# First messages' low parts moved from VectorE to TensorE and ScalarE, and a count of edges moved from VectorE to ScalarE's Sign

### What does this kernel compute?

```python
# x: (3125, 128) f32; src, dst: (103125,) int32, dst sorted; edge_index = stack([src, dst])
row, col = edge_index[0], edge_index[1]
def step(h):
    messages = h[col] @ W_msg.T + b_msg
    agg = segment_sum(messages, row, num_segments=3125)
    gi = agg @ W_ih.T + b_ih
    gh = h @ W_hh.T + b_hh
    i_r, i_z, i_n = split(gi, 3); h_r, h_z, h_n = split(gh, 3)
    r = sigmoid(i_r + h_r); z = sigmoid(i_z + h_z)
    n = tanh(i_n + r * h_n)
    return (1 - z) * n + z * h
h = maximum(layernorm(x), 0)
for _ in range(5): h = step(h)
out = x + h
```

### Which lines change?

The low part of a first message no longer comes from VectorE. The message's matmul leaves its PSUM group open; once ScalarE has written the high part as f16, TensorE multiplies it by minus the identity (a new f16 constant, `minus`) and adds it to the same bank, and ScalarE writes what is left, plus the bias, as the low part (`first_rest` at batches 17, 19 ... 29, `lo_of_first`). The check of the edges found no longer counts with four VectorE comparisons: ScalarE takes the sign of bound minus key over the same cells in four activations with an accumulated sum, at batches 30 to 32 (`sum_signs`), and TensorE sums the four columns over the partitions at batch 33 instead of one column at batch 28. The flag is formed after round 9 instead of round 8, and the DMAs that turn the first messages are issued ahead of other chunks than before. VectorE gets four memsets and three small operations at the start for the constants.

```diff
@@ -61,7 +61,7 @@
     CBANK = (4, 5)
 
     HELD = 1
-    H0_BEFORE = {2: (0, 1), 3: (2, 3), 4: (4, 5), 5: (6,)}
+    H0_BEFORE = {2: (0, 1), 3: (2, 3, 4), 4: (5, 6)}
     H0_AT = 16
     EARLY_AT = 4
     SLOT_AT = 21
@@ -76,11 +76,10 @@
     LAST = NQ - 1
     PER_BLOCK = NS * P + SW[0] + SW[1]
     KEYS_AFTER = {2: 1, 3: 2, 4: 3, 5: 4}
-    LO_AFTER = {5: (0, 1), 6: (2, 3), 7: (4, 5), 8: (6,)}
-    COUNT_AFTER, FLAG_AFTER = 6, 8
+    FLAG_AFTER = 9
     KEYS_AT = {4 * q + 3: g for q, g in KEYS_AFTER.items()}
     RELU_AT = {b: range(3 * b - 3, min(3 * b, NX)) for b in range(1, (NX + 2) // 3 + 1)}
-    W_AT, XT_AT, MSG_AT, NVAL_AT = 8, 8, 16, 28
+    W_AT, XT_AT, MSG_AT, SIGNS_AT, NVAL_AT = 8, 8, 16, 30, 33
     SUMS_FROM, LEAD, QUOTA = 36, 14, 2
     EARLY = 6
     HELD_MSGS = 5
@@ -152,7 +151,9 @@
         off_i = carve(NG, i32)
         start_i = carve(NG, i32)
         blk_f, cnt_a, off_f, cnt_b, start_f = (small[:, 5 * i:5 * i + 5] for i in range(5))
-        nlow, nhigh, ndiff, onecol, nval = (small[:, 25 + 5 * i:30 + 5 * i] for i in range(5))
+        nlow, nhigh, ndiff, onecol, _ = (small[:, 25 + 5 * i:30 + 5 * i] for i in range(5))
+        minus = carve(P // 2, f16)
+        signs, bias, minus_one = nhigh[:, 0:4], ndiff[:, 0:4], nlow[:, 0:1]
         assert take[0] < H0_AT * RS // 2
 
 
@@ -239,7 +240,9 @@
         msg_turned = [sem(f"msg_turned{j}") for j in range(NT)]
         h0_padded = sem("h0_padded")
         feat_padded = sem("feat_padded")
-        nval_ready = sem("nval_ready")
+        signs_summed = sem("signs_summed")
+        minus_ready = sem("minus_ready")
+        msg_rest = sem("msg_rest")
         nval_summed = sem("nval_summed")
         flag_ready = sem("flag_ready")
         onehots_ready = sem("onehots_ready")
@@ -474,11 +477,19 @@
             nc.vector.memset(xs[0:P, NX - 1, :], 0.0).then_inc(x_padded, 1)
             link(nc.vector.memset(small[:, :], 0.0))
             link(nc.vector.memset(onecol[:, :], 1.0))
+            link(nc.vector.memset(minus_one, -1.0))
+            link(nc.vector.memset(bias[:, 0:1], BLK - 0.5))
+            link(nc.vector.memset(bias[:, 1:2], -0.5))
+            link(nc.vector.memset(bias[:, 2:3], LOW1 - 0.5))
             v.wait_ge(smp_loaded, 16)
             nc.vector.tensor_copy(smp_f[0:1, :], smp_i[0:1, :]).then_inc(smp_conv, 1)
             v.wait_ge(consts, 5)
             link(nc.vector.tensor_copy(blk_f[0:BG, :], blk_i[0:BG, :]))
 
+            link(nc.vector.tensor_scalar(bias[0:BG, 3:4], blk_f[0:BG, NG - 1:NG], float(BLK * (NB - 1)), float(LOW1),
+                                         ALU.is_lt, op1=ALU.mult))
+            link(nc.vector.tensor_scalar(bias[0:BG, 3:4], bias[0:BG, 3:4], -0.5, None, ALU.add))
+            nc.vector.tensor_scalar(minus[:, :], ident[:, :], -1.0, None, ALU.mult).then_inc(minus_ready, 1)
             v.wait_ge(smp_spread, 1)
             def coarse(g0, g1):
 
@@ -575,24 +586,6 @@
             nc.vector.tensor_scalar(lnve, bnmv[:, :, 1], 1e-5, None, ALU.add).then_inc(ln_var, 1)
             copy_first_skey()
 
-            def count_found():
-
-                nc.vector.tensor_scalar(seg_f[0:BG], cl_f[0:BG], float(BLK), None, ALU.is_lt, op1=ALU.add,
-                                        accum_out=nlow[0:BG, 0:1]).then_inc(dv, 1)
-                nc.vector.tensor_scalar(sk_f[0:BG, :, 0:P], cl_f[0:BG, :, 0:P], 0.0, None, ALU.is_lt, op1=ALU.add,
-                                        accum_out=nhigh[0:BG, 0:1]).then_inc(dv, 1)
-                nc.vector.tensor_scalar(sk_f[0:BG, 0:NG - 1, P:CAP], cl_f[0:BG, 0:NG - 1, P:CAP], float(LOW1), None,
-                                        ALU.is_lt, op1=ALU.add, accum_out=nhigh[0:BG, 1:2]).then_inc(dv, 1)
-                nc.vector.tensor_scalar(ndiff[0:BG, 0:1], blk_f[0:BG, NG - 1:NG], float(BLK * (NB - 1)), float(LOW1),
-                                        ALU.is_lt, op1=ALU.mult).then_inc(dv, 1)
-                chain[0] += 4
-                v.wait_ge(dv, chain[0])
-                link(nc.vector.tensor_scalar(sk_f[0:BG, NG - 1, P:CAP], cl_f[0:BG, NG - 1, P:CAP], ndiff[0:BG, 0:1], None,
-                                             ALU.is_lt, op1=ALU.add, accum_out=nhigh[0:BG, 2:3]))
-                link(nc.vector.tensor_reduce(ndiff[0:BG, 1:2], nhigh[0:BG, 0:3], AX.X, ALU.add))
-                nc.vector.tensor_tensor(nval[0:BG, 0:1], nlow[0:BG, 0:1], ndiff[0:BG, 1:2], ALU.subtract
-                                        ).then_inc(nval_ready, 1)
-
             def compare(q, at, rows, width, key, low, last=False):
 
                 shape = [P, rows, width // 2, 2]
@@ -628,13 +621,9 @@
                     weight_scale()
                 if q in KEYS_AFTER:
                     edge_keys(KEYS_AFTER[q])
-                if q == COUNT_AFTER:
-                    count_found()
-                for j in LO_AFTER.get(q, ()):
-                    lo_part(j, j, init_bank[j], featT0)
                 if q == FLAG_AFTER:
                     v.wait_ge(nval_summed, 1)
-                    nc.vector.tensor_scalar(flag[0:1, 0:1], psX[0:1, 0:1], float(E), None, ALU.is_equal
+                    nc.vector.tensor_scalar(flag[0:1, 0:1], psX[0:1, 0:1], float(2 * E), None, ALU.is_equal
                                             ).then_inc(flag_ready, 1)
             v.wait_ge(flag_ready, 1)
             fast = v.value_load(flag[0:1, 0:1], min_val=0, max_val=1)
@@ -752,6 +741,22 @@
             act.wait_ge(ln_var, 1)
             nc.scalar.activation(lnsd, lnve, ACT.Sqrt).then_inc(ln_sd, 1)
 
+            def lo_of_first(j):
+
+                act.wait_ge(msg_rest, j + 1)
+                tile = featT0[j].rearrange("p (k a l) -> p k a l", a=2, l=P)
+                rows = ROWS[CHUNKS[j][0]]
+                nc.scalar.activation(tile[:, :, 1, 0:rows],
+                                     ps[:, init_bank[j], 0:WIDTH[j]].rearrange("p (k l) -> p k l", l=rows),
+                                     ACT.Identity, bias=bcol[:, 7:8]).then_inc(msg_lo, 1)
+
+            def sum_signs(i, cells):
+
+                nc.scalar.activation(seg_f[0:BG].rearrange("p g e -> p (g e)")[:, 0:cells.shape[1] * cells.shape[2]]
+                                     .rearrange("p (g e) -> p g e", e=cells.shape[2]), cells, ACT.Sign,
+                                     bias=bias[0:BG, i:i + 1], scale=-1.0, accum_out=signs[0:BG, i:i + 1]
+                                     ).then_inc(signs_summed, 1)
+
             def copy_keys(g):
 
                 act.wait_ge(keyT_ready, g + 1)
@@ -811,6 +816,19 @@
                 if MSG_AT <= b < MSG_AT + 2 * NT and b % 2 == 0:
                     j = (b - MSG_AT) // 2
                     hi_part(j, j, init_bank[j], featT0)
+                if MSG_AT < b <= MSG_AT + 2 * NT and (b - MSG_AT) % 2 == 1:
+                    lo_of_first((b - MSG_AT) // 2)
+                if b == SIGNS_AT:
+                    act.wait_ge(keys_ready, NG)
+                    sum_signs(0, cl_f[0:BG])
+                if b == SIGNS_AT + 1:
+                    act.wait_ge(signs_summed, 1)
+                    sum_signs(1, cl_f[0:BG, :, 0:P])
+                if b == SIGNS_AT + 2:
+                    act.wait_ge(signs_summed, 2)
+                    sum_signs(2, cl_f[0:BG, 0:NG - 1, P:CAP])
+                    act.wait_ge(signs_summed, 3)
+                    sum_signs(3, cl_f[0:BG, NG - 1:NG, P:CAP])
             act.wait_ge(flag_ready, 1)
             fast = act.value_load(flag[0:1, 0:1], min_val=0, max_val=1)
 
@@ -913,6 +931,7 @@
                 last.then_inc(xT_ready, 1)
 
             edge_key_transposes(0)
+            pe.wait_ge(minus_ready, 1)
 
             def count_blocks(b):
                 q = ROUND_OF[b]
@@ -931,17 +950,24 @@
                                                 start=(t == 0), stop=(t == NS - 1), skip_group_check=True)
                 last.then_inc(blocks_done, 1)
 
-            def feature_product(j, bank=6):
+            def feature_product(j, bank=6, final=True):
 
                 return nc.tensor.matmul(ps[:, bank, 0:WIDTH[j]], WmT[:, :], hT[:, TW * j:TW * j + WIDTH[j]],
-                                        start=True, stop=True)
+                                        start=True, stop=final, skip_group_check=not final)
 
             def first_messages(j):
                 pe.wait_ge(wT_copied, 4)
                 pe.wait_ge(h0_ready, j + 1)
                 if j >= 3:
                     pe.wait_ge(msg_lo, j - 2)
-                feature_product(j, init_bank[j]).then_inc(msg_done, 1)
+                feature_product(j, init_bank[j], final=False).then_inc(msg_done, 1)
+
+            def first_rest(j):
+                pe.wait_ge(msg_hi, j + 1)
+                rows = ROWS[CHUNKS[j][0]]
+                nc.tensor.matmul(ps[:, init_bank[j], 0:WIDTH[j]], minus[:, :],
+                                 featT0[j].rearrange("p (k a l) -> p k a l", a=2, l=P)[:, :, 0, 0:rows],
```

(12 more changed lines are left out.)

### What did one profiled run look like?

The page is one execution under the profiler, slowest core; times in us unless marked ns, Lnnn a source line. Parts: engine busy times, 40 slices in busy tenths (PEclk is TensorE's granted clock), DMA queues, the critical chain, the costliest instruction groups (busy, mean ns, idle before and its releaser), DMA issues.

```text
span 668.1 us, 8310 instructions
## 1 busy us (share of the span) xinstructions
PE 609.6 (91%) x3365; PEld 319.5 (48%) x3365; DVE 314.6 (47%) x505; ACT 216.3 (32%) x394; POOL 18.8 (3%) x36
## 2 busy tenths in 40 slices
PE   0277899999899999999999999999999999999994
PEld 0164565555554444444454444455444455444453
DVE  4999999999971660222242222223122223022224
ACT  0397466666554431111131111121111112111111
POOL 2440000000000000000000000000000000000000
PEclk9998599999999999999999999999999999999996
DMA  5146867787772121000031000031000013300001
GB/s 130 46 96 130 165 108 141 148 149 137 136 130 44 31 49 20 1 0 1 0 64 35 0 0 0 0 63 35 0 0 0 0 30 70 95 1 15 16 15 53
DMA packets 124157, 36.01 MB, mean 54 GB/s; under 512 B 115707, under 2 KB 122906, under 8 KB 124124
## 3 DMA queue, kind: packets, MB, share of 16 engines
q1 hardware_dynamic: 123404, 33.94, 26.0%
q0 software_dynamic: 720, 1.61, 0.8%
HBM read 5.28 MB, written 1.60 MB: 10 GB/s over the span
## 4 chain that ended last, share of the span: by engine, by line
PE 71%; DVE 22%; DMA 4%; issue 2%; ACT 1%; DVEq 0%; ACTq 0%; SPq 0%
PE ps L1039 39%; DVE adj L600 16%; PE ps L1002 4%; PE ps L1009 4%; PE ps L1008 4%; PE ps L1005 4%; PE ps L1003 4%; PE ps L1006 4%; PE ps L936 3%; DMA adj<-msgs 2%; PE ps L954 2%; PE ps L928 1%; DMA adj<-in_dst_dram,adj 1%; DVE adj L567 1%; DVE adj L535 1%
## 5 line engine op out<-in xcount | busy, mean ns | idle before, releaser
L1039 PE MATMUL ps<-adj,msgs 126*128 126x504 f16 (+2 forms) x1400 | 270.2, 352 | 0.0
L1039 PEld LDWEIGHTS ps<-adj,msgs 126*128 126x128 f16 (+1 forms) x1400 | 127.0, 98 | 143.9 <-issue 12.8
L647 DVE SCALAR_TENSOR_TENSOR work<-ps,cols,work 128x504 f32<-128x504 f32 (+1 forms) x35 | 23.9, 682 | 287.4 <-ACT work L820 286.4
L600 DVE TENSOR_TENSOR adj<-work,adj 128x3072 f16<-128x3072 f16 (+1 forms) x129 | 138.4, 1155 | 3.7 <-PE ps L928 3.5
L928 PE MATMUL ps<-adj 128*128 128x150 f16 x972 | 86.6, 232 | 25.7 <-DVE adj L600 22.9
L830 ACT ACTIVATE work<-ps,cols 128x504 f32<-128x504 f32 (+1 forms) x28 | 17.7, 632 | 282.0 <-PE ps L1009 250.8
L928 PEld LDWEIGHTS ps<-adj 128*128 128x128 f16 x972 | 68.7, 104 | 71.1 <-DVE adj L600 39.6
L796 ACT ACTIVATE msgs<-ps 128x450 f16<-128x450 f32 x132 | 71.3, 545 | 42.3 <-PE ps L928 38.2
L954 PE MATMUL ps<-adj,msgs 126*128 126x504 f16 x288 | 84.5, 381 | 0.0
L936 PE MATMUL ps<-hT,WmT 128*128 128x504 f32 (+1 forms) x70 | 34.3, 573 | 1.8 <-DVE adj L535 1.8
L653 DVE TENSOR_TENSOR work<-hT,work 128x504 f32<-128x504 f32 (+1 forms) x35 | 21.8, 624 | 29.1 <-ACT work L824 29.1
(11 more groups left out here) (123 smaller groups left out, 366.3 us busy)
## 6 DMA issues: line engine op xcount, KB each, us to landing
msgs<-in_x_dram SPq DMA_DIRECT2D x1, 1512.0 KB
out_dram<-msgs SPq DMA_DIRECT2D x6, 252.0 KB
msgs<-msgs SPq DMA_TRANSPOSE x28, 3.2
adj<-msgs SPq DMA_TRANSPOSE x19, 5.6
adj<-in_L_gnn_W_ih_dram SPq DMA_DIRECT2D x1, 192.0 KB, 3.7
adj<-in_L_gnn_W_hh_dram SPq DMA_DIRECT2D x1, 192.0 KB, 4.8
adj<-in_dst_dram,adj POOLq DMA_INDIRECT x10, 2.7
msgs<-adj SPq DMA_TRANSPOSE x7, 3.2
```

What stands on the lines that cost most here:

```text
L600: ins = nc.vector.tensor_tensor(slot[q][:, at:at + rows * width].rearrange("p (t j d) -> p t j d", t=rows, d=2), key.broadcast_to(shape), ...
L1039: last = nc.tensor.matmul(bank[:, 0:w], msgs[0:ROWS[k], mpart(0, k, part):mpart(0, k, part) + H], adj[0:ROWS[k], k * RS + TW * j:k * RS + ...
```

### What were the times without the change?

| | before |
|---|---|
| median of 3 runs | 668.83 us (668.03 to 669.1) |
| the profiled execution | 669.89 us |
| its span in the profile | 668.1 us |
| TensorE (PE) busy | 609.6 us, 91% |
| VectorE (DVE) busy | 314.6 us, 47% |
| ScalarE (ACT) busy | 216.3 us, 32% |
| chain that ended last | PE 71%, DVE 22%, DMA 4%, issue 2%, ACT 1% |

### What happened to the run time?

The edit saved 0.6% of the run time.

The changed kernel takes 664.65 us (662.88 to 665.94, 7 runs), against 668.83 us before: 0.994 of the time, with a 95% interval of 0.9926 to 0.9954, or about 4.2 us less. The profiled execution took 664.03 us, its span is 662.2 us.

The account below looks back on a forecast made before the run. The prediction took full VectorE as the bound between about 50 and 80 us: some 8 us leave it, about 3 and 1.5 us come back, about 3.5 us is left, giving 665.4 us, range 661.5 to 669.2 us.

Parts of the forecast that it names:

- What leaves VectorE comes off the path: Between about 50 and 80 us VectorE is full; low parts 4.7 us and count 3.5 us, some 8 us, leave it.
- The pace passes to TensorE and ScalarE: In rounds of batches with two tiles, the loop of TensorE and ScalarE sets the pace, giving back about 3 us.
- The sign sums: At batch 33, the wait for the four sign sums gives back about 1.5 us more.
- The clock: TensorE's clock, 0.58 from 60 to 80 us, decides the spread; full speed there may be worth 2 us more.
- The way to the slower side: Clock still falls during TensorE's added matmuls, early sums begin later, about 671.5 us; slower by over 0.2% had chance 0.14.

### Why was the prediction right, and which of its terms were off?

**The main cause.** The kernel is faster by 4.2 us because VectorE's one-hots set the pace up to about 79 us, and 7.7 us of other work left VectorE there; 2.9 us of it came back as longer waits of VectorE (4.8 us instead of 1.9), and 4.8 us was left. The trace shows it: round 11 of the one-hots begins at 79.29 us instead of 84.09 us. With 8.9 us of idle work put back on VectorE, and the rest of the change kept, the gain was gone (669.83 us). In the change and the six other variants that were run, the kernel's time less the start of that round stayed between 583.7 and 586.0 us, while that start moved by 8.8 us.

**What leaves VectorE comes off the path.** The prediction took VectorE, at 19.9 us busy of 20, for the bound, and put 8 us on what leaves it. Right: it was 7.7 us from start to next start, and when the sign sums were left out of the kernel all of it arrived (round 11 at 76.23 us, 7.9 us earlier, the kernel 659.97 us).

**The pace passes to TensorE and ScalarE.** The prediction gave this a loss of about 3 us, from rounds of 5 to 5.9 us while first messages are made. The loop was the longer one, as foretold, but the rounds were at the short end: every second message matmul starts at 51.43, 56.27, 61.44 and 66.59 us, a round apart, so a round took 4.8 to 5.2 us, 5.2 us also where a copy of edge keys was in it, for which 5.9 us had been taken. And VectorE may run up to two rounds ahead and felt only the end of it, one wait of 1.69 us. The term was too large by 1.3 us.

**The sign sums.** The prediction took about 1.5 us for a wait at batch 33, where TensorE sums the signs over the partitions. The size was too small and the mechanism only half of it; this is the step that the prediction had wrong in part. Without the sign sums the kernel takes 659.97 us instead of 664.65 us, and round 11 begins 3.1 us earlier; so they cost 3.1 us up to there and 4.7 us by the medians (4.1 us when each is taken against the kernel before measured beside it), and occupy ScalarE for 3.4 us. With the sums in place but nobody waiting for them the time stays at 664.58 us: it is enough that the copies of counts, which free the two PSUM banks that TensorE alternates on, stand behind them on ScalarE. In the change TensorE stopped 1.12 us for one such copy and 2.06 us for the sums, and VectorE waited 1.25 us for the flag, 0.69 us for batch 35 and 1.22 us behind the first early sums at half clock, 3.16 us in all; with the sums left out the clock did not fall. In the kernel that doesn't wait for them the clock fell about 4 us sooner than in the change, at some 70.5 us, and by an estimate it made some 0.3 us of the late start of round 10, as a batch of counts took 0.81 us instead of 0.50 us, so the loss there is not the copies' alone. The Trainium skill says in "PSUM — Partial Sum Buffer", section "Engine vs sequencer instructions", that ScalarE's queue is strict first in, first out; the trace agrees, with a copy at 73.04 us right behind the last sum in the kernel that doesn't wait for them.

**The sum.** The prediction had 8 less 3 less 1.5, or 3.5 us. The trace has 7.7 less 1.69 less 3.16, plus the 1.9 us that VectorE had waited for slow early sums before, 4.8 us. The work that leaves was too large by 0.3 us and the loss to the loop by 1.3 us, the loss to the signs too small by 1.7 us, and the 1.9 us stood in the range and not in the sum. That the forecast of 665.4 us came within 0.8 us is in part luck, as the errors in the two losses cancel.

**The clock.** The prediction named it as what decides the spread, worth up to 2 us. In the change it held at 1.00 from 55 to 70 us and was low for some 3.5 us around 76 us, when the first early sums took 1.04 us instead of 0.59 us for two matmuls; before it had been 0.50 from 65 to 80 us. With TensorE kept busy by idle matmuls in the kernel before, the clock stayed at 1.00 and the time fell to 666.39 us, by 2.3 us: the size was right, and the clock alone doesn't explain the gain of 4.2 us. The Trainium skill, in "TensorE: Matmul & The Clock Gate", section "What's actually happening", says that activity releases the throttle; the trace agrees, as the clock held at 1.00 with the idle matmuls added, and was at the 1.2 GHz level soon after TensorE had been nearly idle from 69.7 to 73.4 us, busy for 0.52 us. When it falls doesn't follow from that stretch alone: in the kernel that doesn't wait for the sums TensorE was busy for 1.88 us of it, and the clock was at half already at 71 us.

**The way to the slower side** was a clock that falls while TensorE has the added matmuls, for 671.5 us. It didn't come: the added matmuls took 0.39 us each (the last and smaller one 0.22 us), at full speed, and the first early sums began at 75.48 us instead of 79.44 us.

**What the two parts are worth.** Moving the low parts alone takes the kernel to 661.98 us, the count alone to 666.16 us, both to 664.65 us. With the low parts gone VectorE has time to spare ahead of round 8, where it otherwise waits 1.69 us for TensorE. The count of 3.6 us there costs 2.0 us (661.98 against 659.97 us; 1.6 us against the kernel before measured beside each), while the same count as Signs on ScalarE, which is busy for 15.28 us of 20 even without them, costs 4.7 us (4.1 us). Whether the Signs would cost less at other batches was not run, nor was the new order of the message DMAs by itself; it came with the low parts in every kernel, and with VectorE filled again it brought nothing.

**Still open.** The span of the profiled executions differs by 5.9 us, more than the 4.2 us of the medians; the profiled execution before took 669.89 us, above its median, and the one after 664.03 us, below it. Of the 5.9 us round 11 accounts for 4.8 us. In the chain of the kernel before, VectorE's one-hots hand over at 162.83 us to a DMA transpose of 7.34 us, and another of 7.36 us follows at 175.04 us; neither is in the chain after. One such transpose stands in the chain with the low parts alone, with the count alone, with TensorE kept busy, with the sums not waited for and with the sums left out, and none in that with VectorE filled again, so it doesn't go with the change. What it adds was not settled, nor why the sign sums cost 4.1 to 4.7 us by the medians but 3.1 us up to round 11; the spans of the two profiled executions, 662.2 and 658.8 us, differ by 3.4 us.

### What carries over to other kernels?

Before moving work from a full engine to one with idle time, ask what the second engine's queue holds behind it: a 1.35 us operation between short copies that free PSUM banks stopped TensorE for 1.12 us here, whether or not anybody waited for its result. Work on the engine that sets the pace costs nothing as far as it only fills a wait that this engine has further on, so move parts one at a time and count the waits after each; here moving the first part made the second not worth moving. The low granted clock cost little here, as VectorE set the pace: it lasted for some 20 us, VectorE waited 1.9 us for it, and holding it at full speed gave 2.3 us.

### What did the runs show of the hardware?

- The Sign with an accumulated sum was hardly cheaper on ScalarE than the count on VectorE: 1354 ns and another 194 ns for reading the accumulator at 105x1280 f32, against 1478 ns and 79 ns; at 105x640 it was 830 against 811 ns. The Trainium skill's "ScalarE: Activation LUTs", section "What ACT_TABLE_LOAD costs", gives 280 ns and 0.833 ns for each element of a partition where the bias is a column, by which an estimate for 1280 elements is 1346 ns; the 1354 ns agree.
- Work nobody reads can hold the clock: with 58 idle matmuls of 256 columns behind seven batches, where TensorE otherwise waited for VectorE, the granted clock stayed at 1.00 from 55 to 90 us, where it had been at half for some 20 us.
